# Four of eight heads summed densely: two pairs share one bf16 spread, two tables stream through a ring

## What was changed

Heads 4 to 7 are dense, 0 to 3 gathered. `sel` becomes bf16, and each score is split into three bf16 pieces (`d_top`, `d_mid`, `d_low`) that are spread by three matmuls with the same `sel` chunk; the rank goes along with the first. A unit is now one chunk of two heads: 64 units an item. The tables of heads 6 and 7 stay in SBUF; those of heads 4 and 5 are read from HBM for every item, four chunks at a time, into a ring of four places. The copies of weights and tokens into second buffers go; both have two buffers by the item's parity. The gather has two buffers instead of three, and the table of places is new.

```diff
-DENSE = (6, 7)
+DENSE = (4, 5, 6, 7)
-GROUPS = CHUNKS // 2
+PAIRS = ND // 2
+UNITS = PAIRS * CHUNKS
+PIECE = 4
+PIECES = CHUNKS // PIECE
+RING = 4
-SUMS_LATE = 2
-SCORES_LATE = 5
-DENSE_LATE = 14
-NGB = 3
+SCORES_LATE = 4
+DENSE_LATE = 30
+NGB = 2
...
-        d_in = sb("d_in", [P, ND, P])
-        d_rank = sb("d_rank", [P, ND, P], BF16)
-        sel_rank = sb("sel_rank", [P, CHUNKS, P], BF16)
-        tab = sb("tab", [P, ND, CHUNKS, P])
-        sel = sb("sel", [P, CHUNKS, P])
+        d_top = sb("d_top", [P, 2, ND, P], BF16)
+        d_mid = sb("d_mid", [P, ND, P], BF16)
+        d_low = sb("d_low", [P, ND, P], BF16)
+        d_rem = sb("d_rem", [P, ND * P])
+        sel = sb("sel", [P, CHUNKS, P], BF16)
+        tab = sb("tab", [P, 2, CHUNKS, P])
+        ring = sb("ring", [P, RING, 2, PIECE, P])
...
+            def load_tables(b, pieces):
+                for j in pieces:
+                    if j >= RING:
+                        sp.wait_ge(s_d_sum, b * UNITS + (j - RING + 1) * PIECE)
+                    elif not isinstance(b, int) or b > 0:
+                        sp.wait_ge(s_d_sum, (b - 1) * UNITS + (j - RING + PIECES + 1) * PIECE)
+                    sp.dma_start(ring[:, j % RING, :, :, :],
+                                 table[DENSE[0] * NKEY * NKEY:DENSE[2] * NKEY * NKEY, :].rearrange(
+                                     "(i p c) d -> p i c d", i=2, c=CHUNKS)[:, :, j * PIECE:(j + 1) * PIECE, :]).then_inc(s_tab[j % RING], 16)
...
             def pair_scores(b, u):
 
                 if u > 1:
-                    pe.wait_ge(s_d_w, b * ND * GROUPS + u - 1)
-                i, c = u // GROUPS, 2 * (u % GROUPS)
-                for k in range(2):
-                    mm(pair_bank[u % 2][:, k * P:(k + 1) * P], sel[:, c + k, :], d_in[:, i, :], start=True, stop=True)
-                for k in range(2):
-                    last = mm(pair_bank[u % 2][:, (2 + k) * P:(3 + k) * P], sel_rank[:, c + k, :], d_rank[:, i, :], start=True, stop=True)
-                last.then_inc(s_pairs, 1)
+                    pe.wait_ge(s_d_w, b * UNITS + u - 1)
+                c, two = u % CHUNKS, slice(u // CHUNKS * 2, u // CHUNKS * 2 + 2)
+                both, scores = pair_bank[u % 2][:, :], pair_bank[u % 2][:, 0:2 * P]
+                mm(both, sel[:, c, :], d_top[:, :, two, :].rearrange("k s i t -> k s (i t)"), start=True, stop=False)
+                mm(scores, sel[:, c, :], d_mid[:, two, :].rearrange("k i t -> k (i t)"), start=False, stop=False)
+                mm(scores, sel[:, c, :], d_low[:, two, :].rearrange("k i t -> k (i t)"), start=False, stop=True).then_inc(s_pairs, 1)
...
+                if pair == 0 and c % PIECE == 0:
+                    j = c // PIECE
+                    pe.wait_ge(s_tab[j % RING], (b * (PIECES // RING) + j // RING + 1) * 16)
+                pe.wait_ge(s_d_w, b * UNITS + u + 1)
...
+                if c == 0:
+                    mm(acc_bank[:, 2 * pair * P:(2 * pair + 2) * P], const("neg_iota", 0, 1).broadcast_to([P, P]), cst[:, 0:2 * P],
+                       start=True, stop=False)
+                for i in range(2):
+                    rows_of = ring[:, c // PIECE % RING, i, c % PIECE, :] if pair == 0 else tab[:, i, c, :]
+                    last = mm(acc_bank[:, (2 * pair + i) * P:(2 * pair + i + 1) * P], rows_of, d_w[:, u % 2, i, :],
+                              start=False, stop=c == CHUNKS - 1 and i == 1)
                 last.then_inc(s_d_sum, 1)
...
+                    a(d_top[:, 0, :, :].rearrange("p i t -> p (i t)"), pair_bank[0][:, :], ACT.Copy).then_inc(s_d_top, 1)
+                    a(d_top[:, 1, :, :].rearrange("p i t -> p (i t)"), pair_bank[1][:, :], ACT.Copy)
+                    yield "dm"
+                    act.wait_ge(s_d_rem, cur + 1)
+                    a(d_mid[:, :, :].rearrange("p i t -> p (i t)"), d_rem[:, :], ACT.Copy).then_inc(s_d_mid, 1)
...
+                    tt(d_rem[:, :], pair_bank[0][:, :], d_top[:, 0, :, :].rearrange("p i t -> p (i t)"), ALU.subtract).then_inc(s_d_rem, 1)
...
+                    tt(d_low[:, :, :].rearrange("p i t -> p (i t)"), d_rem[:, :], d_mid[:, :, :].rearrange("p i t -> p (i t)"),
+                       ALU.subtract).then_inc(s_d_in, 1)
```

More of the change, by code:

```diff
@@ L186, in tower @@
         tok = sb("tok", [C, D])
-        res = sb("res", [P, D])
+        res = sb("res", [P, 2, D])
         stats = sb("stats", [P, 6])
@@ L325, in tower @@
         s_fexp2 = sem("s_fexp2")
-        s_weight2 = sem("s_weight2")
+        s_sel = sem("s_sel")
+        s_tab = [sem(f"s_tab{i}") for i in range(RING)]
         s_d_ps = sem("s_d_ps")
+        s_d_top = sem("s_d_top")
+        s_d_rem = sem("s_d_rem")
+        s_d_mid = sem("s_d_mid")
         s_d_in = sem("s_d_in")
@@ L387, in tower @@
         R2 = {k: n for n, k in enumerate((
[L388 to L391, removed]
+            "top8", "rep", "top16", "idx", "cands", "fin8", "rep_f", "fin16", "shift", "rep_d", "chosen", "depth", "code0", "code1",
+            *(f"{step}{i}{k}" for i in range(ND) for k in range(2) for step in ("miss", "dist")), "fsum", "shifted"), 1)}
         NROUTE, NSECOND = len(R), len(R2)
@@ L415, in group_hops @@
         def group_hops(u):
-            last = u == ND * GROUPS - 1
+            last = u == UNITS - 1
             return ([(f"p{u + 1}", 1.2)] if not last else []) + (
-                [(f"v{u - 1}", 0.9)] if u else []) + ([(f"k{u - 1}", 0.4)] if u and u % GROUPS == 0 else []) + (
+                [(f"v{u - 1}", 0.9)] if u else []) + ([(f"k{u - 1}", 0.4)] if u and u % CHUNKS == 0 else []) + (
                 [(f"x{u}", 0.6), (f"w{u}", 0.8)]) + ([(f"v{u}", 0.9), (f"k{u}", 0.4)] if last else [])
@@ L431, in tower @@
                      ("x2c", 0.6), ("sims", 3.6), ("simcp", 1.2)])
-        def choose_hops(pieces):
-            return ([("r0", 1.2), ("r1", 1.2), ("r2", 2.2), ("r3", 1.2), ("r4", 1.2), ("keys", 0.5), ("cands", 1.2), ("fin8", 0.8),
+        TOP16_HOPS = [("r0", 1.2), ("r1", 1.2), ("r2", 2.2), ("r3", 1.2), ("r4", 1.2)]
+        CHOOSE_HOPS = ([("keys", 0.5), ("cands", 1.2), ("fin8", 0.8),
                      ("finx", 0.7), ("repf", 1.0), ("fin16", 0.8), ("fidx", 0.7), ("shift", 0.4), ("early", 0.5), ("e", 0.0)]
-                    + [x for k in range(pieces) for x in ((f"e{k}", 1.0), (f"l{k}", 1.2), (f"lr{k}", 1.1))] + [("rows", 0.4)])
@@ L438, in tower @@
-        M_HOPS = MIX_HOPS + choose_hops(2) + [("w_next", 0.8)]
-        SECOND_HOPS = (choose_hops(1) + [("repd", 0.5), ("depth", 1.2), ("codes", 0.5)]
-                       + [(f"o{i}{k}", t) for i in range(ND) for k, t in ((0, 1.2), (1, 1.2), (2, 1.2), (3, 1.2))]
+                    + [x for k in range(2) for x in ((f"e{k}", 1.0), (f"l{k}", 1.2), (f"lr{k}", 1.1))] + [("rows", 0.4)])
+        M_HOPS = MIX_HOPS + TOP16_HOPS + CHOOSE_HOPS + [("w_next", 0.8)]
+        SECOND_HOPS = (TOP16_HOPS + [("cands", 0.8), ("fin8", 0.8), ("repf", 1.0), ("fin16", 0.8), ("shift", 0.4), ("e", 0.0),
+                        ("repd", 0.5), ("depth", 1.2), ("codes", 0.5)]
+                       + [(f"o{i}{k}", 1.2) for i in range(ND) for k in range(4)]
@@ L441, in tower @@
                        + [("w2", 0.8), ("lnf", 0.5), ("sh", 0.4)])
-        DENSE_HOPS = [("dt", 1.4), ("dc", 0.8), ("p0", 1.2)] + [x for u in range(ND * GROUPS) for x in group_hops(u)]
-        DENSE_CUT = len(DENSE_HOPS) - sum(len(group_hops(u)) for u in range(ND * GROUPS - DENSE_LATE, ND * GROUPS))
+        DENSE_HOPS = ([("dt", 1.4), ("dc", 1.2), ("dr", 0.8), ("dm", 0.8), ("dl", 0.8), ("p0", 1.2)]
+                      + [x for u in range(UNITS) for x in group_hops(u)])
+        DENSE_CUT = len(DENSE_HOPS) - sum(len(group_hops(u)) for u in range(UNITS - DENSE_LATE, UNITS))
@@ L485, in tower @@
                 (names(DENSE_HOPS[DENSE_CUT:]), names(DENSE_HOPS[:DENSE_CUT])),
-                (names([x for h in range(NG - SUMS_LATE, NG) for x in sum_hops(h)]),
-                 ["hand_w"] + names([x for h in range(NG - SUMS_LATE) for x in sum_hops(h)])),
+                ([],
+                 names([x for h in range(NG) for x in sum_hops(h)])),
                 (names([x for p in range(HEADS - SCORES_LATE, HEADS) for x in head_hops(p)]),
-                 ["hand_x"] + names([x for p in range(HEADS - SCORES_LATE) for x in head_hops(p)])))
+                 names([x for p in range(HEADS - SCORES_LATE) for x in head_hops(p)])))
         def pipeline(eng, tokenizer, mixer, second, dense, sums, scores):
@@ L538, in nothing @@
             return iter(())
-        qpk = got[0:32, 0, 0:8, :].rearrange("p k d -> p (k d)")
-        pkk = got[0:32, 0, 8:16, :].rearrange("p k d -> p (k d)")
+        qpk = diag[0:32, 0:8, :].rearrange("p k d -> p (k d)")
+        pkk = diag[0:32, 8:16, :].rearrange("p k d -> p (k d)")
         LOADS_0 = [(cst[:, 0:CONST_FIRST], consts[:, 0:CONST_FIRST]), (chan[:, :], cvec)]
@@ L554, in tower @@
                  (ffn_wo[D:P, :, :], wo_ffn.rearrange("(h d) n -> d h n", d=D))]
```

(143 more changed lines are left out.)

93 lines of the change are left out of this document (32 added, 61 removed), and 44 rows, old and new, of the table AT.

## What the kernel has to compute

```python
sim = jnp.einsum('pbnhd,pkhd->pbnhk', q, pk_keys)          # 2 x 64 scores per token and head
scores, idx = jax.lax.top_k(sim, PK_TOPK)                  # 16 + 16
score = (scores[0][..., :, None] + scores[1][..., None, :]).reshape(b, n, HEADS, PK_TOPK * PK_TOPK)
final_scores, pk_idx = jax.lax.top_k(score, FINAL_TOPK)    # 16 of the 4096 rows of the head
final_scores = jax.nn.softmax(final_scores, axis=-1)
# rows of keys_table and values_table at final_indices, weighted and summed
```

## Where the time went without the edit

| what | value |
| --- | --- |
| median of 3 runs | 4204.72 us |
| profiled execution, its time and its span | 4233.26 us, 4231.5 us |
| PE busy | 3851.4 us (91%), 24098 matmuls |
| DVE busy | 2887.6 us (68%) |
| ACT busy | 2757.8 us (65%) |
| POOL busy | 2973.0 us (70%) |
| mean granted TensorE clock | 0.901 of full |
| chain of waits, shares of the span | PE 57%, ACT 25%, DVE 9%, POOL 5%, issue 4% |

### Its profile

The page is one execution under the profiler, slowest core; times in us unless marked ns, Lnnn a source line. Parts: engine busy times, 40 slices in busy tenths (PEclk is TensorE's granted clock), DMA queues, the critical chain, the costliest instruction groups (busy, mean ns, idle before and its releaser), DMA issues.

```text
span 4231.5 us, 76828 instructions
## 1 busy us (share of the span) xinstructions
PE 3851.4 (91%) x24098; PEld 3078.7 (73%) x24098; DVE 2887.6 (68%) x13437; ACT 2757.8 (65%) x8034; POOL 2973.0 (70%) x3079
## 2 busy tenths in 40 slices
PE   5689999999999999999999999999999999999886
PEld 2357777777777777777777777777777777777776
DVE  2377676777676677677677767777776767776761
ACT  3366676666677667677667667776766766766643
POOL 0157777777777777777777777777777777777776
PEclk7679989999888899999899989999998889998898
DMA  3012212222212222222221212222222112222221
GB/s 109 12 39 53 51 50 52 54 53 52 51 51 52 53 52 51 52 54 53 52 54 51 52 51 52 53 54 54 54 52 52 50 52 53 53 52 51 53 54 45
DMA packets 110250, 220.53 MB, mean 52 GB/s; under 512 B 55752, under 2 KB 56176, under 8 KB 109584
## 3 DMA queue, kind: packets, MB, share of 16 engines
q0 software_dynamic: 98304, 201.52, 18.7%
q1 hardware_dynamic: 11536, 14.08, 1.1%
HBM read 214.36 MB, written 1.05 MB: 51 GB/s over the span
## 4 chain that ended last, share of the span: by engine, by line
PE 57%; ACT 25%; DVE 9%; POOL 5%; issue 4%; DMA 0%; SPq 0%; DVEq 0%; POOLq 0%; ACTq 0%
PE bank L837 12%; PE bank L798 8%; PE bank L667 7%; ACT diag L1041 6%; PE bank L820 6%; POOL got L612 5%; ACT L863 4%; PE bank L655 3%; PE bank L682 3%; ACT d_exp L1015 2%; PE bank L847 2%; PE bank L848 2%; PE bank L800 2%; PE bank L652 2%; PE bank L832 1%
## 5 line engine op out<-in xcount | busy, mean ns | idle before, releaser
L612 POOL DMA_INDIRECT got<-in_table,rows x3072 | 2971.8, 967 | 1238.2 <-issue 915.1
L1041 ACT ACTIVATE diag<-cst,weight 128x128 f32<-128x128 f32 x3072 | 956.4, 396 | 20.8 <-PE bank L837 17.5
L837 PE MATMUL bank<-diag,got 128*128 128x128 f32 x6144 | 794.6, 291 | 36.2 <-DMA got<-in_table,rows 21.4
L837 PEld LDWEIGHTS bank<-diag,got 128*128 128x128 f32 x6144 | 758.2, 205 | 77.1 <-issue 54.3
L1472 DVE SCALAR_TENSOR_TENSOR d_w<-bank,d_exp 128x256 f32<-128x256 f32 x1024 | 431.5, 423 | 539.7 <-ACT d_exp L1015 250.4
L798 PE MATMUL bank<-d_in,sel 128*128 128x128 f32 x4096 | 730.5, 305 | 32.3 <-DVE d_w L1472 31.3
L820 PE MATMUL bank<-d_w,tab 128*128 128x128 f32 x4096 | 727.4, 304 | 0.0
L798 PEld LDWEIGHTS bank<-d_in,sel 128*128 128x128 f32 x4096 | 603.6, 211 | 120.1 <-issue 71.1
L820 PEld LDWEIGHTS bank<-d_w,tab 128*128 128x128 f32 x4096 | 591.8, 208 | 45.8 <-DVE d_w L1472 22.9
L1015 ACT ACTIVATE d_exp<-bank 128x256 f32<-128x256 f32 x1024 | 371.4, 372 | 116.4 <-PE bank L800 109.4
L1048 ACT ACTIVATE qt<-bank 64x128 f32<-64x128 f32 x256 | 67.7, 265 | 445.1 <-PE bank L837 439.7
(11 more groups left out here) (285 smaller groups left out, 6337.3 us busy)
## 6 DMA issues: line engine op xcount, KB each, us to landing
got<-in_table,rows POOLq DMA_INDIRECT x3072
sel<-in_pairs SPq DMA_DIRECT2D x1, 2048.0 KB, 9.1
wave<-in_x SPq DMA_DIRECT2D x32, 50.0 KB
cst<-in_consts SPq DMA_DIRECT2D x1, 1059.0 KB, 7.1
mlp<-in_mw SPq DMA_DIRECT2D x1, 1024.0 KB, 9.3
out_h<-res_o SPq DMA_DIRECT2D x32, 32.0 KB
conv_w<-in_w SPq DMA_DIRECT2D x1, 512.0 KB, 3.7
conv_w<-in_w SPq DMA_DIRECT2D x2, 256.0 KB, 4.0
```

The lines of the kernel that those rows point to most:

```text
L612: pool.indirect_dma_start(got[:, g, k, :], None, table, bass.IndirectOffsetOnAxis(ap=rows[:, h * TOPK + k:h * TOPK + k + 1], axis=0)).then ...
L837: last = mm(kvt_ps, got[:, h % NGB, k, :], diag[:, k, :], start=k == 0, stop=k == TOPK - 1)
L1041: last = a(diag[:, k, :], const("ident"), ACT.Copy, scale=weight[:, h, k:k + 1])
```

## On the chip

Change in run time: +10.6%.

The changed kernel takes 4657.1 us (median of 10, 4650.9 to 4661.3) against 4210.3 us before (median of 10, 4181.4 to 4230.7): ratio 1.106, 95% interval 1.1025 to 1.1091, or 447 us, 14 us an item. The prediction was 4700 us, range 4520 to 4900.

What follows compares the result with a forecast made beforehand. The prediction took TensorE to bound the kernel: matmuls add 18 us an item, 19 or so at clock 0.9, less 3 us from waits and clock; about 4205 + 32 x 15.5 = 4700 us, range 4520 to 4900.

Steps and rivals of the forecast that it cites:

- TensorE bounds the kernel: TensorE, busy 91% of the span with almost no gaps mid-run, sets the time, so its matmuls are counted per item.
- The unit's matmul time (0.88 us): On TensorE, a unit after: 0.44 us for 1024 bf16 columns plus 0.44 us for four fp32 table passes; 64 make 56 us.
- the gathered head's (3.67 us): TensorE time of one gathered head; two of them go, counted as 7 us less an item.
- A slip in the sum: TensorE's unit before: 0.44 us fp32 spread, 0.11 us bf16 matmuls, 0.50 us table, taken as about 1.0 us, 32 us for 32.
- 18 us an item by the forecast: Net TensorE matmul time added by the change, +19 us or so at the mean clock of 0.9.
- I give 3 us an item: Time TensorE gets back from fewer kvt waits, gaps filled by twice as many units, and perhaps a higher clock.
- The forecast's way to end not slower: Waits for kvt and the low clock after them nearly vanish, returning some 18 us an item; time stays near 4200 us.
- The other engines have room: GpSimd loses a third of its gathers, ScalarE trades diagonals for exponentials, VectorE gains some 20 us on 90 us an item.
- the 15.5 us an item that the forecast charged: Net time added per item, charged to TensorE; 32 items of it on about 4205 us give the forecast.
- The ring: Table reads from HBM: 4 MB an item replace 2 MB of gathers and should not be felt.

## Afterwards

### Why the time was predicted and the cause was not

The time fell in the range (4657 us, forecast 4700), as did the direction. The reason given, that TensorE bounds the kernel and its added matmuls add time, did not hold; that the number came so close is in part luck.

**The main cause.** The change doubles the units of dense work from 32 to 64 an item, each of them an exponential on ScalarE and a mask on VectorE between two visits to TensorE, in a fixed order with two banks. With the exponentials, masks and waits of the 32 units of the second pair (heads 6 and 7) left out, and every matmul kept, the changed kernel took 4314.7 us: 342 of the 447 us were gone. With those operations kept but cut from 256 to 32 columns it took 4500.4 us, so 157 us are their columns and 185 us their fixed part and the round trips (by the ratios to the kernel before, 188 and 168 us). With the distances of two of the four dense heads on VectorE left out, and nothing else, it took 4581.4 us: 76 us. That this may be added to the 342 us was not tried. Not tried either is another order of the same units: the change brought a new table of places, and a better one might hide more of the round trips.

**"TensorE bounds the kernel: it is busy 91%."** This step failed. Adding 14 us of matmuls an item to the kernel before left it at 4211.8 us (ratio 0.993), where the sum would have it near 4660. Taking 14 us of matmuls an item from the kernel after won 30 us of 450; the rest went into more idle time and a lower clock (0.97 to 0.934). A matmul's record holds its whole latency, so gaps and low clock hide in "busy". The Trainium skill, in Perfetto Trace Analysis, section Identifying the Most-Contended Engine, calls matmul busy time a poor measure because matmuls are pipelined, and puts in its place the share of peak arithmetic and the share of time in weight loads. The trace agrees as to weight loads: they were busy 73% of the span before, and 78% in the kernel that took the added matmuls for nothing.

**The unit's matmul time (0.88 us) and the gathered head's (3.67 us).** Right: 0.88 and 3.68 us. A slip in the sum is small: 0.44, 0.11 and 0.50 us make 1.05 us for a unit before, 33.6 us for 32 and not 32, so the units add 23 us and not 24. The added TensorE work, 18 us an item by the forecast, was counted well and charged wrongly.

**"I give 3 us an item" for waits and clock.** Near in size, and wrong in what it is made of. From its first to its last start, 31 items apart, one matmul of the mixer takes 125.1 us an item before (94.7 to 3972.8 us) and 137.8 us after (100.4 to 4370.8 us). By the shares of the stretch from 1000 to 3400 us, an estimate, 10.0 of the 125 us went to the low clock (granted 0.92) and 7.1 to idle time; of the 138 us, 1.4 (granted 0.99) and 11.5. So TensorE's work at full clock rose by some 17 us, and some 4 us came back: 8.6 of clock, less 4.4 of new waiting, where the forecast had waits shrink. This account of TensorE's time comes out near the forecast, but it is no cause: it adds up in the same way when TensorE is held up by other engines. The forecast's way to end not slower was that waits and low clock give back 18 us; the clock came back nearly whole, and more waiting took half of that. The 12.7 us an item make 392 us over the 31 items; the rest of the 428 us between the two profiled executions lies at the start and the end of the pipeline.

**"The other engines have room."** Wrong. VectorE's added work was sized well (20 us an item forecast, 17 measured, 2887.6 to 3421.9 us) but not free: VectorE is over 95% busy through two neighbouring stretches of 10 us within an item, and TensorE's waits for masks rose from 5.8 to 81.4 us of 2400. GpSimd had had no room before the change either: a gather every 1.25 us, 96 an item, is 120 of the 127 us of one item. Four gathered heads take that floor away, but the kernel before stood only just above it: with one idle gap of TensorE filled by eight matmuls of zero weights it won 68 us and then had GpSimd in 59% of its chain, with 2399 of 2400 us taken by gathers and the pauses behind them. So the 15.5 us an item that the forecast charged to TensorE's matmuls lie elsewhere for the most part: 342 us, 10.7 us an item, in the operations and round trips of the second pair, and some 3 us an item in the matmuls (below). That the two sums match is luck.

**The ring.** 4 MB an item were forecast not to be felt. No wait of TensorE for it shows in the trace; a run without it was not made. The two gather buffers in place of three are not felt either: TensorE waits for gathered rows 2.0 us of 2400.

What TensorE's matmuls do cost shows where the second pair's exponentials, masks and waits are left out: TensorE is busy 97% of the time in mid-run at full clock, and 4314.7 us is 104 us above the kernel before. Had the hand-offs of that pair been free, the change would still have lost those 2%.

### What to carry to other kernels

Before a sum is charged to an engine, ask whether it has slack that "busy" hides: low granted clock, latency inside records, and, on the others, idle time that follows every instruction (0.30 us after every gather). A cheap test is to add work that does nothing: here 450 us of zero matmuls cost nothing, which one such run would have shown before any summing. Read its clock with it, as the added work raised the clock from 0.92 to 1.00 and that paid for some 10 of the 14 us an item. In a fixed interleaved order over several engines, count round trips and small operations per item as well as columns. Fewer, larger units would save both; that was not tried here.

### What the runs showed of the hardware

- TensorE's granted clock fell to 0.50 behind single waits, and its mean did not go with idle time in total: before, 380 us idle and 0.901; after, 506 us idle and 0.97; with half of the changed kernel's table matmuls left out, 725 us idle and 0.934. With more matmuls of zero weights in the kernel before, and no wait over 0.8 us mid-run, it was 0.974, and 1.00 mid-run. The length of the wait alone does not decide it. Before the change a wait of 1.31 us was followed by 0.50 (the first two lines below: a matmul with the wait before it, then a stretch with its granted clock behind the count of records). After it one of 1.43 us was followed by 1.00 (the last two lines), and with half of the table matmuls left out so were waits of 1.66 and 1.82 us. What decides stays open.

```profile
2093.59 0.69 PE L854 MATMUL bank<-vw,prob_t 128*128 128x64 f32 x2 [1.31 <-ACT prob_t L1059]
```

```profile
2095.00:2100.00 5.00, 5.00 (x19) 0.50 0.21 52
```

```profile
2142.47 0.39 PE L832 MATMUL bank<-d_top,sel 128*128 128x512 bf16 x1 [1.43 <-DVE d_w L1524]
```

```profile
2145.00:2150.00 5.00, 5.00 (x39) 1.00 0.22 56
```

- With matmuls whose weights are all zero added, the clock rose from 0.92 to 1.00.
- An exponential of 256 columns from PSUM took 376 ns and one of 32 columns 191 ns, a mask 422 and 187 ns. The Trainium skill, in Perfetto Trace Analysis, section Optimizing Scalar/DVE Operations, says that each such instruction carries a data-access overhead of its own and that larger operations help where the engine is full; the trace agrees in kind: an eighth of the columns still took about half of the time.
- An indirect DMA of 128 rows held GpSimd for 0.94 us and the next started 0.30 us later, so 70% busy was close to full.
